# An attention and expert kernel on one core: warm-up matmuls and a rearranged opening, and two scalar-engine moves in every body

## The chip, the cores and the metric

The kernel runs on one core of a Trainium2 chip. The metric is the device time of one execution in microseconds (us); lower is better.

## What is computed

The input is x, 8 batches of 512 x 512 values in float32. Each batch goes through a conditioning product, an RWKV attention block, a residual and a stencil, and then a router that sends each token to one of 8 experts:

```python
xc = einsum('bct,bcd->bdt', x, weights[subjects])      # conditioning; xc is h below
h_prev = h shifted by one token
mixed_p = h + (h_prev - h) * maa_p                     # for p in v, k, r, g
v, k, r = mixed_v @ Wv.T, mixed_k @ Wk.T, mixed_r @ Wr.T
g = gelu(mixed_g @ Wg.T)
# 16 heads of 32, a scan over chunks with a decay table per head
y = (r @ k * Wmat) @ v + (r @ state) * wb
z = groupnorm(y) * ln_w + ln_b
x1 = x + (z * g) @ Wo.T
du = zX * lap_x(x1) + zY * lap_y(x1) + zR * x1 * (1 - x1)
out = x1 + expert(du) * gate                           # top-1 of 8 experts, two 512x512 layers
```

## The kernel before

The work is written out per engine, and every engine runs its own instructions in the order in which they are written. Semaphores are the only order between engines. There is no planner: the order in each engine's `body(b)` decides.

**Bodies.** `attention_bodies` unrolls ten bodies. Body b does three things at once: the projections and the attention of batch b (`now`), the end of the attention and the output product of batch b-1 (`before`), and, where `now` still holds, the stencil and router of batch b-2 (`lap`). So body 0 is the first, without a batch before it; body 1 has a batch before it and no stencil; the bodies 2 to 7 have all three.

**Precision.** A float32 product is made of three fast ones. Each operand is split into a high part, which ScalarE rounds off by a copy (`mix_high` writes `mix_hi`, `p_high` writes `p_hi`, `z_high` writes `z_hi`), and a low part, which VectorE gets by a subtraction (`mixed_low`, `p_low`, `z_low`). `split_product` then issues three matmuls (L457 to L459).

**Projections.** `project(b, p, ...)` runs over four tiles `tt` of the contraction and four banks `m`: 48 matmuls for each of p = V, K, R, G. Tile number t = 4p + tt of a body goes through five steps, two tiles at a time: `h_scaled(t)` on ScalarE (L851), `mixed_tile(t)` on VectorE (L1132), `mix_high(t)` on ScalarE (L861), `mixed_low(t)` on VectorE (L1138), and then TensorE. V fills the banks HIGH, and K, R and G all fill the banks LOW, so each of these waits bank by bank until ScalarE has moved the one before out (`proj_evac`, L900, four moves of a bank). K's first two banks also wait for `deviation(b-1, 2)` and `deviation(b-1, 3)` (L1045 a logarithm, L1047 an exponential), which read the variance of the batch before from those banks. After R, TensorE does `output_product(b-1)`, which waits for all four `z_low`, and then G.

**The order around the changed calls in bodies 2 to 7.** ScalarE: ..., `lap_factor(b-2, 0)`, `h_scaled` 6 and 7, `lap_factor(b-2, 1)` (L915), `z_high(b-1, 0)` (L1051), `mix_high(6)`, `deviation(b-1, 3)`, `mix_high(7)`, `proj_evac(V)`, the tiles 8 and 9, `z_high` 1 and 2, `h_scaled` 10 and 11, `proj_evac(K)`, ... VectorE: `mixed_tile` 6 and 7, `z_low(b-1, 0)` (L1296), `normalize(b-1, 2)`, `laplacian(b-2, 0)`, `mixed_low` 6 and 7, the tiles 8 and 9, `z_low` 1, `normalize(b-1, 3)`, tiles 10 and 11, `laplacian(b-2, 1)`, ..., `laplacian(b-2, 2)`, `z_low(b-1, 3)`.

**The opening.** SyncE issues the loads: x and the conditioning weights of batch 0, then the value weights `p_raw[PV_]` (L387, 1 MB), then seven small loads that count into `s_cst`, five that count into `s_cst2` (the last is `trash`, L402), then the other weights. TensorE starts with 16 float32 products of the conditioning (L747; each shows as two instructions). ScalarE waits for `s_cst`, then makes the decay tables by 16 + 1 + 4 + 1 exponentials (L823 to L829), then `p_high(PV_)` (L869), then the four `h_evac` (L835). VectorE waits for `s_cst2`, then takes the mean over each head's 32 columns off the value weights (L1429 to L1433), then `p_low(PV_)` (L1145). In body 0, `p_high` and `p_low` of the other weights stand between the tiles, and VectorE also finishes the tables: `tables(0)` (L1113) masks, `tables(1)` (L1119) adds the bonus.

Of the kernel before, what the change touches and what calls it, by code (L numbers as in the profile page):

```python
# [24 lines left out]
P = 128  # L25
B, T, D = 8, 512, 512
KT = D // P
# [12 lines left out]
RING = 4  # L40
EXP_LN, GELU = "natural_log_exp_and_others", "gelu_and_others"
# [55 lines left out]
def build(nc, x, subj, zxyr, wcond, maa, wproj, wo, decay_heads, decay_rows, bonus, ln_wb, router_w,  # L97
# [3 lines left out]
    with ctx:  # L101
# [118 lines left out]
        s_wp = [sem(f"s_wp{i}") for i in range(5)]  # L220
        s_resid = sem("s_resid")
# [146 lines left out]
        def _(sp):  # L368
# [21 lines left out]
            load_p(PV_)  # L390
# [14 lines left out]
            sp.wait_ge(s_plo, PR_ + 1)  # L405
# [48 lines left out]
        def _(pe):  # L454
# [36 lines left out]
            def output_product(b):  # L491
                pe.wait_ge(s_plo, 5)
# [250 lines left out]

            for r in range(KT):
# [7 lines left out]
            pe.wait_ge(s_init, 2)  # L752
# [62 lines left out]
        def _(act):  # L815
# [5 lines left out]
            act.wait_ge(s_tab, 2)  # L821
            for h in range(H):
                act.activation(decay[:, h % G, h // G, :], table_cst[:, C_LAG:C_LAG + P], ACT.Exp,  # L823
                               scale=rate_h[:, 1, h:h + 1]).then_inc(s_exp, 1)
            act.activation(kpow[:], rate_h[:, 1, :], ACT.Exp, scale=cst[:, C_TAIL:C_TAIL + 1]).then_inc(s_exp, 1)
            for g in range(KT):
                act.activation(rpow[:, g, :], table_cst[:, C_Q:C_Q + P], ACT.Exp,
                               scale=rate_p[:, 1, g:g + 1]).then_inc(s_exp, 1)
            act.activation(wpow[:], rate_p[:, 1, :], ACT.Exp, scale=float(P)).then_inc(s_exp, 1)  # L829
# [33 lines left out]
            def p_high(p):  # L863

                if p == PV_:
                    act.wait_ge(s_wv, 3)
                else:
                    act.wait_ge(s_wp[p], 16)
# [14 lines left out]
            def proj_evac(b, p, banks):  # L883
                if p == PG_:
                    act.preload_act_table_set(GELU)
                for m in range(KT):
                    act.wait_ge(s_proj, b.at(16, 4 * p + m + 1))
                    if m == 0:
                        if p == PV_:
                            wait(act, s_pv, b.at(16, 0))  # L890
                        if p == PR_:
                            act.wait_ge(s_plo, PG_ + 1)
# [37 lines left out]
            def body(b):  # L930
# [714 lines left out]
```

## Time and profile before

| | us |
|---|---|
| median of 3 runs | 1114.16 (1113.69 to 1114.81) |
| the profiled execution | 1114.38 |
| its span, first to last instruction | 1112.5 |
| TensorE busy | 977.8 (88% of the span) |
| VectorE busy | 722.0 (65%) |
| ScalarE busy | 501.6 (45%) |
| GpSimd busy | 192.3 (17%) |
| mean granted TensorE clock | 0.946 of full |

The profile is taken in one execution. Its span leaves out 1.9 us that lie around the instructions. Busy time says how much an engine worked, and not whether anything waited for it; where TensorE stood idle, and what ended that, is what the trace is asked for.

### The profile page before, as it was taken

The numbers are of one execution on the slowest core, as the hardware profiler recorded it, in microseconds if no ns is written. First come the engines' busy times: TensorE is split into PE (matmuls) and PEld (weight loads), VectorE is DVE, ScalarE is ACT, GpSimd is POOL, SyncE is SP. The second block draws the span as 40 slices with busy tenths as digits, with TensorE's granted clock in tenths as the row PEclk, the third lists the DMA queues.
The fourth block names the chain that finished last, engine by engine and source line by source line (L and its number), as shares of the span: only waits on it lengthen the run. The fifth ranks groups of instructions, "written<-read, shape, count | busy, mean of one in ns | idle before, by whom it ended". The sixth has DMA issues, their size and how long they took to land.

```text
span 1112.5 us, 18286 instructions
## 1 busy us (share of the span) xinstructions
PE 977.8 (88%) x7232; PEld 735.1 (66%) x7232; DVE 722.0 (65%) x1404; ACT 501.6 (45%) x806; POOL 192.3 (17%) x134
## 2 busy tenths in 40 slices
PE   6889999999999999999999899998575179999992
PEld 2665785677677667767766686677354168787882
DVE  3766844893886679388758938884865526575541
ACT  4753733662473366337335633653251034443530
POOL 0003010110200211011012102100303403333422
PEclk9899999999999999999999999998667589999997
DMA  7019203004101400320130023011152164758642
GB/s 264 19 54 360 83 19 115 1 5 161 46 1 63 147 1 1 128 82 1 48 134 31 0 96 115 1 39 58 39 189 95 43 241 86 237 110 256 108 56 38
DMA packets 39010, 99.33 MB, mean 89 GB/s; under 512 B 5922, under 2 KB 6178, under 8 KB 34834
## 3 DMA queue, kind: packets, MB, share of 16 engines
q1 hardware_dynamic: 30066, 70.82, 18.2%
q0 software_dynamic: 8864, 27.40, 9.9%
q8 instruction: 55, 0.90, 0.3%
q14 instruction: 25, 0.20, 0.1%
HBM read 58.23 MB, written 35.78 MB: 85 GB/s over the span
## 4 chain that ended last, share of the span: by engine, by line
PE 59%; DVE 14%; ACT 9%; issue 7%; DMA 7%; POOL 2%; SPq 1%; DVEq 0%; ACTq 0%; POOLq 0%
PE bank L457 13%; PE bank L459 12%; PE bank L458 12%; PE bank L466 8%; PE bank L550 3%; DMA w_raw<-in_w 3%; DMA xw<-in_wcond 3%; PE bank L582 2%; PE bank L641 2%; PE bank L627 2%; DVE mixed_even L1132 2%; DVE mix_lo L1138 2%; ACT mix_hi L861 2%; DVE mixed_odd L1132 1%; PE bank L649 1%
## 5 line engine op out<-in xcount | busy, mean ns | idle before, releaser
L457 PE MATMUL bank<-mix_hi,p_hi 128*128 128x512 f32 x384 | 157.2, 409 | 20.7 <-ACT kr L900 11.6
L459 PE MATMUL bank<-mix_hi,p_lo 128*128 128x512 f32 x384 | 150.8, 393 | 0.0
L458 PE MATMUL bank<-mix_lo,p_hi 128*128 128x512 f32 x384 | 150.4, 392 | 0.0
L466 PE MATMUL bank<-xw 128*128 128x512 f32 x224 | 104.8, 605 | 4.2 <-DMA xw<-in_wcond 4.2
L457 PEld LDWEIGHTS bank<-mix_hi,p_hi 128*128 128x128 f32 x384 | 72.7, 189 | 42.9 <-issue 14.7
L1262 DVE TENSOR_TENSOR att<-bank,decay 128x512 f32<-128x512 f32 x128 | 81.2, 680 | 22.3 <-PE bank L582 18.0
L1593 POOL DMA_INDIRECT out_rows<-res,tok_i x32 | 66.9, 2092 | 148.2 <-DVE res L1477 140.9
L1518 POOL TENSOR_TENSOR att<-x1h 128x512 f32<-128x512 f32 x28 | 43.1, 1549 | 250.6 <-DVE du L1167 158.3
L459 PEld LDWEIGHTS bank<-mix_hi,p_lo 128*128 128x128 f32 x384 | 72.4, 189 | 15.8
L1529 POOL TENSOR_TENSOR rdec<-kr,rpow 128x512 f32<-128x512 f32 x24 | 31.3, 1327 | 288.9 <-ACT zt L896 199.2
L458 PEld LDWEIGHTS bank<-mix_lo,p_hi 128*128 128x128 f32 x384 | 72.8, 189 | 12.7
L466 PEld LDWEIGHTS bank<-xw 128*128 128x128 f32 x224 | 39.7, 190 | 51.0 <-issue 41.0
L924 ACT ACTIVATE rdec<-bank 128x512 f32<-128x512 f32 x32 | 18.9, 596 | 109.2 <-PE bank L522 97.8
L1138 DVE TENSOR_TENSOR mix_lo<-mixed_odd,mix_hi 128x512 fp32r<-128x512 f32 x64 | 57.9, 905 | 14.9 <-ACT mix_hi L861 14.9
L1199 DVE TENSOR_TENSOR lg<-bank,rb_sb 128x32 f32<-128x32 f32 x8 | 1.5, 191 | 99.3 <-PE bank L550 99.3
L861 ACT ACTIVATE mix_hi<-mixed_even 128x512 fp32r<-128x512 f32 x64 | 40.4, 631 | 52.9 <-DVE mixed_even L1132 27.1
L851 ACT ACTIVATE mixed_even<-hs,maa_not 128x512 f32<-128x512 f32 x64 | 46.0, 718 | 39.8 <-DVE mix_lo L1138 39.6
L1132 DVE SCALAR_TENSOR_TENSOR mixed_even<-hs,maa_sb,mixed_even 128x512 f32<-128x512 f32 x64 | 52.7, 824 | 15.3 <-ACT mixed_even L851 15.1
L457 PE MATMUL bank<-wo_hi,z_hi 128*128 128x512 f32 x128 | 52.2, 408 | 8.5 <-issue 8.5
L457 PE MATMUL bank<-p_hi,mix_hi 128*128 128x512 f32 x128 | 54.4, 425 | 6.0 <-DVE mix_lo L1138 6.0
L1308 DVE SCALAR_TENSOR_TENSOR zt<-yc,lnwb,zt 128x128 f32<-128x128 f32 x128 | 56.5, 503 | 0.0
L1132 DVE SCALAR_TENSOR_TENSOR mixed_odd<-hs,maa_sb,mixed_odd 128x512 f32<-128x512 f32 x64 | 53.9, 843 | 1.0
(169 smaller groups left out, 2204.5 us busy)
## 6 DMA issues: line engine op xcount, KB each, us to landing
w_raw<-in_w SPq DMA_DIRECT2D x16, 1024.0 KB, 14.1
slots<-du POOLq DMA_DIRECT2D x8, 1032.0 KB
rows_sb<-slots SPq DMA_DIRECT2D x8, 1032.0 KB, 4.8
xw<-in_x SPq DMA_DIRECT2D x32, 256.0 KB, 2.9
xw<-in_wcond SPq DMA_DIRECT2D x32, 256.0 KB, 3.6
x1h<-in_x SPq DMA_DIRECT2D x8, 1024.0 KB, 4.9
out_rows<-x1h SPq DMA_DIRECT2D x8, 1024.0 KB
x1h<-x1h SPq DMA_DIRECT2D x16, 224.0 KB
```

The costliest lines, as they stand in the source:

```text
L457: pe.matmul(dst, lhs_hi, rhs_hi, start=start, stop=False)
L458: pe.matmul(dst, lhs_hi, rhs_lo, start=False, stop=False)
L459: return pe.matmul(dst, lhs_lo, rhs_hi, start=False, stop=stop)
L466: last = pe.matmul(dst[:], xw[:, 0, r, m * P:(m + 1) * P], xw[:, 1, r, :], start=r == 0, stop=r == KT - 1)
L851: act.activation(mixed[t % 2][:], hs[:, tt, 1:T + 1], ACT.Copy, scale=maa_not[:, p, tt:tt + 1]).then_inc(s_scaled, 1)
L861: act.activation(mix_hi[:, t % RING, :], mixed[t % 2][:], ACT.Copy).then_inc(s_mhi, 1)
L1132: dve.scalar_tensor_tensor(m, hs[:, tt, 0:T], maa_sb[:, p, tt:tt + 1], m, ALU.mult, ALU.add).then_inc(s_mixed, 1)
L1138: dve.tensor_tensor(mix_lo[:, t % RING, :], mixed[t % 2][:], mix_hi[:, t % RING, :].bitcast(F32), ALU.subtract).then_inc(s_mix, 1)
L1262: dve.tensor_tensor(att[:, i, :], HIGH[i][:], decay[:, i, :, :].rearrange("p h q -> p (h q)"), ALU.mult).then_inc(s_mask, 1)
L1308: dve.scalar_tensor_tensor(z_chunk(zt, c)[:, g], yc[:, c % 2, g * P:(g + 1) * P].rearrange("p (q r) -> p r q", r=KT), lnwb[:, 1, g:g + 1], ...
L1518: pool.tensor_tensor(lv_of(b)[:, n % 2, :], x1h[:, r, :], x1h[:, r + 2, :], ALU.add).then_inc(s_lv, 1)
L1593: pool.indirect_dma_start(out, bass.IndirectOffsetOnAxis(tok_i[:, e, r:r + 1], 0), res[:, e, r, :], None, compute_op=ALU.add).then_inc(s_a ...
```

## The change

In the opening: 28 small matmuls of a tile of ones go ahead of TensorE's first products. The value weights are loaded, centred and split in quarters, each with its own semaphore, and `project` waits for V's low part by quarters. ScalarE makes the decay tables inside body 0, after `mix_high(5)`, and no longer ahead of everything. In body 0 the `p_high` and `p_low` of R, G and the output weights come later, and `tables(0)` comes before tile 8 and no longer before tile 14. In all bodies, `deviation(b-1, 3)` stands before `z_high(b-1, 0)` and no longer after `mix_high(6)`, and `proj_evac(K)` stands before `h_scaled(10)` and no longer after `h_scaled(11)`.

```diff
             load_xw(Step(0, 0))
-            load_p(PV_)
+            for tt in range(KT):
+                sp.dma_start(p_raw[PV_][:, tt, :], wproj[PV_][tt * P:(tt + 1) * P, :]).then_inc(s_wpv[tt], 16)
...
             def project(b, p, banks, free, between=None):
-                pe.wait_ge(s_plo, p + 1)
+                if p != PV_:
+                    pe.wait_ge(s_plo, p)
                 for tt in range(KT):
+                    if p == PV_:
+                        pe.wait_ge(s_vlo, tt + 1)
...
+            pe.wait_ge(s_init, 2)
+            for n in range(WARM_UP):            # WARM_UP = 28
+                pe.matmul(HIGH[n % 4][:, 0:P], ones[:], ones[:], start=True, stop=True)
...
-            act.wait_ge(s_tab, 2)
-            for h in range(H):
-                act.activation(decay[...], table_cst[...], ACT.Exp, ...)
...
+            def decay_tables():
+                act.wait_ge(s_tab, 2)
+                for h in range(H):
+                    act.activation(decay[...], table_cst[...], ACT.Exp, ...)
...
-            p_high(PV_)
+            for tt in range(KT):
+                act.wait_ge(s_wv, 3 * tt + 3)
+                act.activation(p_hi[:, PV_, tt, :], p_raw[PV_][:, tt, :], ACT.Copy).then_inc(s_vhi, 1)
             for m in range(KT):
                 h_evac(Step(0, 0), m, LOW[m])
...
                     mix_high(b, 5)
                     if not before:
-                        p_high(PR_)
+                        decay_tables()
...
                     lap_factor(b - 2, 1)
                 if before:
+                    deviation(b - 1, KT - 1)
                     z_high(b - 1, 0)
                 if now:
                     mix_high(b, 6)
-                if before:
-                    deviation(b - 1, KT - 1)
-                if now:
                     mix_high(b, 7)
+                    if not before:
+                        p_high(PR_)
                     proj_evac(b, PV_, HIGH)
-                    if not before:
-                        p_high(PG_)
                     h_scaled(b, 8)
                     h_scaled(b, 9)
                     mix_high(b, 8)
                     mix_high(b, 9)
+                    if not before:
+                        p_high(PG_)
...
                 if now:
+                    proj_evac(b, PK_, LOW)
                     h_scaled(b, 10)
                     h_scaled(b, 11)
-                    proj_evac(b, PK_, LOW)
                     mix_high(b, 10)
                     mix_high(b, 11)
...
-                elif now:
-                    p_high(4)
...
                     mix_high(b, 15)
+                    if not before:
+                        p_high(4)
...
                     # VectorE, body
                     mixed_low(b, 5)
-                    if not before:
-                        p_low(PR_)
...
                     mixed_low(b, 7)
                     if not before:
-                        p_low(PG_)
+                        p_low(PR_)
+                        tables(0)
...
                     mixed_tile(b, 11)
+                if now and not before:
+                    p_low(PG_)
...
-                        p_low(4)            # before tile 12
-                        tables(0)           # before tile 14
...
                         tables(1)
+                        p_low(4)
...
-            dve.wait_ge(s_wp[PV_], 16)
-            dve.tensor_reduce(vmean, wv, ...); dve.tensor_scalar(...); dve.tensor_tensor(wv, wv, vmean, SUB)
-            p_low(PV_)
+            for tt in range(KT):
+                dve.wait_ge(s_wpv[tt], 16)
+                # the same three operations on the quarter [:, tt, :]
+            for tt in range(KT):
+                dve.wait_ge(s_vhi, tt + 1)
+                dve.tensor_tensor(p_lo[:, PV_, tt, :], p_raw[PV_][:, tt, :], p_hi[:, PV_, tt, :], SUB).then_inc(s_vlo, 1)
```

## Rows read from the trace of the kernel before

**Rows 1.** Waits of TensorE: us in total, times, longest us.

```profile
PE bank L457 <- ACT kr L900: 11.6, 8, 3.4
PE bank L457 <- ACT sq L1047: 9.0, 6, 1.5
```

**Rows 2.** Timeline of TensorE in a body with a stencil: start, us, [idle before].

```profile
416.36 0.50 PE L457 MATMUL bank<-mix_hi,p_hi 128*128 128x512 f32 x1 [1.52 <-ACT sq L1047]
...
421.26 0.47 PE L457 MATMUL bank<-mix_hi,p_hi 128*128 128x512 f32 x1
...
428.05 0.47 PE L457 MATMUL bank<-mix_hi,p_hi 128*128 128x512 f32 x1 [1.08 <-ACT kr L900]
...
440.88 0.47 PE L457 MATMUL bank<-wo_hi,z_hi 128*128 128x512 f32 x1 [1.39 <-issue]
```

**Rows 3.** Timeline of ScalarE in the same body.

```profile
413.94 0.62 ACT L1051 ACTIVATE z_hi<-zt 128x512 fp32r<-128x512 f32 x1
...
414.98 0.67 ACT L1045 ACTIVATE sq<-bank,eps 128x512 f32<-128x512 f32 x1
...
416.22 0.61 ACT L861 ACTIVATE mix_hi<-mixed_odd 128x512 fp32r<-128x512 f32 x1
...
427.33 2.04 ACT L900 ACTIVATE kr<-bank 128x512 f32<-128x512 f32 x4
```

**Rows 4.** Timeline of VectorE in the same body.

```profile
414.59 0.69 DVE L1296 TENSOR_TENSOR z_lo<-zt,z_hi 128x512 fp32r<-128x512 f32 x1 [0.43 <-ACT z_hi L1051]
...
420.50 0.68 DVE L1138 TENSOR_TENSOR mix_lo<-mixed_even,mix_hi 128x512 fp32r<-128x512 f32 x1
421.10 1.78 DVE L1138 TENSOR_TENSOR mix_lo<-mixed_odd,mix_hi 128x512 fp32r<-128x512 f32 x1
...
428.86 0.73 DVE L1132 SCALAR_TENSOR_TENSOR mixed_even<-hs,maa_sb,mixed_even 128x512 f32<-128x512 f32 x1
...
440.10 0.68 DVE L1296 TENSOR_TENSOR z_lo<-zt,z_hi 128x512 fp32r<-128x512 f32 x1
```

**Rows 5.** Timeline of the opening, SyncE's issues and TensorE.

```profile
5.97 0.43 SPq L387 DMA_DIRECT2D att<-in_wproj  x1
...
8.03 16.85 PE L747 MATMUL bank<-xw 128*128 128x512 f32 x32 [8.03 <-DMA xw<-in_wcond]
```

**Rows 6.** Timeline of the opening, VectorE and ScalarE.

```profile
17.95 4.79 ACT L823 ACTIVATE decay<-yc,rate_h 128x128 f32<-128x128 f32 x16 [0.32 <-DVE rate_p L1107]
...
18.63 2.29 DVE L1429 TENSOR_REDUCE sq<-att 128x64 f32<-128x2048 f32 x1 [0.71 <-DMA trash<-in_consts]
...
21.18 2.29 DVE L1433 TENSOR_TENSOR att<-att,sq 128x2048 f32<-128x2048 f32 x1
...
24.10 1.89 ACT L869 ACTIVATE p_hi<-att 128x2048 fp32r<-128x2048 f32 x1
...
27.81 0.72 ACT L851 ACTIVATE mixed_even<-hs,maa_not 128x512 f32<-128x512 f32 x1
```

**Rows 7.** Timeline of body 0, TensorE: V, R and G begin.

```profile
30.91 0.77 PE L457 MATMUL bank<-p_hi,mix_hi 128*128 128x512 f32 x1 [6.02 <-DVE mix_lo L1138]
...
56.23 0.47 PE L457 MATMUL bank<-mix_hi,p_hi 128*128 128x512 f32 x1 [1.71 <-ACT kr L900]
...
70.73 0.47 PE L457 MATMUL bank<-mix_hi,p_hi 128*128 128x512 f32 x1 [3.38 <-ACT kr L900]
```

**Rows 8.** Timeline of body 0, ScalarE and VectorE.

```profile
37.67 0.75 DVE L1132 SCALAR_TENSOR_TENSOR mixed_even<-hs,maa_sb,mixed_even 128x512 f32<-128x512 f32 x1
...
39.72 1.90 ACT L869 ACTIVATE p_hi<-x1h 128x2048 fp32r<-128x2048 f32 x1
...
65.40 3.31 DVE L1113 TENSOR_TENSOR decay<-decay,yc 128x128 f32<-128x128 f32 x16
```

**Rows 9.** By stretch: busy TensorE, weight loads, VectorE, ScalarE, GpSimd; granted clock; DMA.

```profile
72.00:75.00 3.00, 3.00 (x8) 2.32 (x7) 2.40 (x8) 1.85 (x3) 0.00 (x0) 0.50 0.00 0
...
56.20:67.20 11.00, 10.97 (x48) 8.93 (x48) 8.17 (x17) 8.06 (x12) 0.00 (x0) 1.00 0.00 1
```

More of the change, by code:

```diff
@@ L40 @@
 RING = 4
+WARM_UP = 28
 EXP_LN, GELU = "natural_log_exp_and_others", "gelu_and_others"
@@ L220, in build @@
         s_wp = [sem(f"s_wp{i}") for i in range(5)]
+        s_wpv = [sem(f"s_wpv{i}") for i in range(KT)]
+        s_vhi = sem("s_vhi")
+        s_vlo = sem("s_vlo")
         s_resid = sem("s_resid")
@@ L404, in _ @@
                 load_p(p)
-            sp.wait_ge(s_plo, PR_ + 1)
+            sp.wait_ge(s_plo, PR_)
             def body(b):
@@ L820, in _ @@
             act.activation(rate_p[:, 0, :], rate_p[:, 1, :], ACT.Exp).then_inc(s_exp, 1)
-            act.wait_ge(s_tab, 2)
-            for h in range(H):
[L823 to L829, printed above, removed]
+            def decay_tables():
+                act.wait_ge(s_tab, 2)
+                for h in range(H):
+                    act.activation(decay[:, h % G, h // G, :], table_cst[:, C_LAG:C_LAG + P], ACT.Exp,
+                                   scale=rate_h[:, 1, h:h + 1]).then_inc(s_exp, 1)
+                act.activation(kpow[:], rate_h[:, 1, :], ACT.Exp, scale=cst[:, C_TAIL:C_TAIL + 1]).then_inc(s_exp, 1)
+                for g in range(KT):
+                    act.activation(rpow[:, g, :], table_cst[:, C_Q:C_Q + P], ACT.Exp,
+                                   scale=rate_p[:, 1, g:g + 1]).then_inc(s_exp, 1)
+                act.activation(wpow[:], rate_p[:, 1, :], ACT.Exp, scale=float(P)).then_inc(s_exp, 1)
             def h_evac(b, m, src):
@@ L863, in p_high @@
             def p_high(p):
[L865 to L868, printed above, removed]
+                act.wait_ge(s_wp[p], 16)
                 act.activation(p_hi[:, p, :, :] if p < 4 else wo_hi[:], p_raw[p], ACT.Copy).then_inc(s_phi, 1)
-            p_high(PV_)
+            for tt in range(KT):
+                act.wait_ge(s_wv, 3 * tt + 3)
+                act.activation(p_hi[:, PV_, tt, :], p_raw[PV_][:, tt, :], ACT.Copy).then_inc(s_vhi, 1)
             for m in range(KT):
@@ L1354, in body @@
                 if now:
-                    if not before:
-                        p_low(4)
                     mixed_tile(b, 12)
@@ L1365, in body @@
                     mixed_low(b, 13)
-                    if not before:
-                        tables(0)
                     mixed_tile(b, 14)
@@ L1424, in _ @@
             dve.wait_ge(s_cst2, n_cst2)
[L1427 to L1434 removed]
+            for tt in range(KT):
+                wv = p_raw[PV_][:, tt, :].rearrange("p (h n) -> p h n", n=N)
+                dve.wait_ge(s_wpv[tt], 16)
+                dve.tensor_reduce(vmean[:, tt, :], wv, AX.X, ALU.add).then_inc(s_wv, 1)
+                dve.wait_ge(s_wv, 3 * tt + 1)
+                dve.tensor_scalar(vmean[:, tt, :], vmean[:, tt, :], 1.0 / N, None, ALU.mult).then_inc(s_wv, 1)
+                dve.wait_ge(s_wv, 3 * tt + 2)
+                dve.tensor_tensor(wv, wv, vmean[:, tt, :].unsqueeze(2).to_broadcast([P, H, N]), ALU.subtract).then_inc(s_wv, 1)
+            for tt in range(KT):
+                dve.wait_ge(s_vhi, tt + 1)
+                dve.tensor_tensor(p_lo[:, PV_, tt, :], p_raw[PV_][:, tt, :], p_hi[:, PV_, tt, :].bitcast(F32),
+                                  ALU.subtract).then_inc(s_vlo, 1)
             for t in (0, 2):
```

13 lines of the change are left out of this document (3 added, 10 removed).

## The prediction

> **What bounds the kernel now.** The first view is the page's busy time, which the table above repeats: TensorE works 88% of the span, so a saved microsecond counts where TensorE waits and nowhere else. The second is the view of waits [rows 1]. Two of its lines belong to this change: TensorE waits six times for `deviation`'s exponential, 1.5 us each, and eight times for the move of a bank of K or R. The third is TensorE's timeline. Body 1 has no pause in its projections. Each of the six bodies 2 to 7 has the same three, and rows 2 show one of these bodies: 1.52 us inside K's first tile, 1.08 us ahead of R, 1.39 us ahead of the output product. The remaining pauses of the two lines lie in body 0: 1.71 us ahead of R and 3.38 us ahead of G, and ahead of V an idle 6.02 us [rows 7].
>
> The change goes for these pauses. So the question is which chain stands right behind each. For that I read ScalarE's and VectorE's timelines beside TensorE's in one such body [rows 3, 4].
>
> ScalarE: `z_high(b-1, 0)` starts at 413.94, and `deviation` at 414.98. Its two operations end just after the next one starts at 416.22, and K's second bank starts at 416.36. VectorE: it waits 0.43 us for that `z_high`, does `z_low` at 414.59, then a normalization and a stencil step, and reaches the low part of tile 6 at 420.50, done at 421.18. TensorE takes up tile 6 at 421.26. So the pause of 1.52 us costs nothing by itself: tile 6 arrives 0.08 us before it is used, and without the pause TensorE would wait for tile 6 instead. From 414.59 to the last `z_low` at 440.10, done at 440.78, VectorE has no idle time over 0.2 us in the timeline, and the output product starts 0.1 us later, at 440.88 [rows 2, 4]. (The view writes "issue" there, but the program's wait is for the fourth `z_low`.) In this stretch VectorE is the bound, and it hangs on `z_high(b-1, 0)`.
>
> **The moves in all bodies.** `deviation(b-1, 3)` comes ahead of `z_high(b-1, 0)`. The two operations occupy ScalarE for 416.22 - 414.98 = 1.24 us. They now start at 413.94, end near 415.2, and K's second bank can start at 416.36 - 1.04 = 415.32: the pause shrinks from 1.52 to 0.48 us. But `z_high` starts at 415.18 and not at 413.94, and behind it wait `z_low` and everything that VectorE does after it. Tile 6 is ready at 421.18 + 1.24 = 422.42. TensorE gets there at 421.26 - 1.04 = 420.22 and waits 2.3 us. K ends 1.2 us later than before. Tile 7, at 421.10 before and 1.78 us long, also moves by 1.24 and still comes before the 2.7 us of tile 6's matmuls are done.
>
> `proj_evac(K)` comes ahead of `h_scaled` 10 and 11. The first bank of K is ready 2.0 us before K ends, so ScalarE could move it while K runs, and the 1.08 us ahead of R would go. But ScalarE comes to it only after the `z_high` of chunk 2, which is 1.24 us later; with two `h_scaled` of 0.6 us less ahead of it, it starts at 427.33 as before, and R starts at 428.05 as before. From K's later end at 427.9 that is a pause of 0.1 us. R gains nothing, since its third tile, 10, comes from VectorE 1.24 us later. The four moves last 2.04 us; `h_scaled(10)` ends 0.7 us behind them, at 430.0, and VectorE wants it at 428.86 + 1.24 = 430.10. That fits by 0.1 us, so this move costs nothing more. The last `z_low` comes 1.24 us later, and so does the output product. Behind it no chain of VectorE's presses: it stands idle ahead of the residual, so nothing gives the time back and nothing adds to it. I take 1.24 us for each of six bodies, **+7.4 us**. Bounds: 1.0 (if a stretch of VectorE closes up by its small gaps) and 1.7 (if `h_scaled(10)` comes late by some tenths), so 6 to 10 us. Body 1 has slack: its projections ran without a pause, tile 6 there lies some microseconds ahead of its use, and I take 0.
>
> **The opening.** Three more issues of SyncE at 0.43 us and a little between them [rows 5] put every small load up to 1.5 us later. VectorE's mean starts when `trash` has landed, at 18.63 [rows 6]. I take +1.0 us (bounds 0, if the issues only fill time in which the transfers queue anyway, and 1.5), so 19.6. The mean took 23.47 - 18.63 = 4.84 us in whole pieces. In quarters it has 4 x (0.68 + 0.2 + 0.68) = 6.24 us, with 0.68 us for 512 elements [rows 4]. ScalarE's last `p_high` quarter ends 0.6 us after that, at 26.5. Before, `p_high` ended at 24.10 + 1.89 = 25.99, and the first `h_scaled` started 1.82 us behind it, at 27.81, and V 3.10 us behind that. So V now starts at 26.5 + 1.8 + 3.1 = 31.4 and not at 30.91, **+0.5 us** (bounds -0.5 and +1.0). The tables are no longer ahead of this chain, but VectorE's later and longer mean is, and takes their place.
>
> [...]
>
> The warm-up changes nothing on this chain. TensorE's first products run from 8.03 for 16.85 us [rows 5] and have long ended when ScalarE moves their banks behind 25.99. Even at half the time they would not free it earlier. Their clock is lost again in the idle time ahead of V. From above: 56 small instructions at a quarter of 16.85/32 = 0.53 us are 7.4 us, which ends when the data land; at half of 0.53 each (if the weight loads set the pace) 14.8 us, the products end at 33, and V is some 6 us late. I take the former, since the moving part is a quarter.
>
> **Body 0.** The tables take ScalarE 24.10 - 17.95 = 6.15 us and now start where `p_high(R)` did, at 39.72 [rows 8]; they end at 45.87. `h_scaled(6)` 0.72, then from `mixed_tile` to the operation behind the pair 39.72 - 37.67 = 2.05: 48.6. `p_high(R)` 1.90: 50.5. VectorE: `p_low` 2.29 and `tables(0)` 3.31: 56.1. Tiles 8 and 9, 2.05: 58.2. `p_high(G)` 1.90: 60.1. First bank of K moved and R started, 0.72 as in rows 2 and 3: 60.8; successive operations overlap by about 0.1 us, so 60.5. Before, R started at 56.23 [rows 7]: **+4.3 us**. R and G then each take 11.0 us [rows 9]. `tables(0)` no longer stands ahead of tile 14, so R's banks are moved while R ends, and the 3.38 us ahead of G go: **-3.4 us**. The granted clock was 0.50 for 3.0 us after that pause [rows 9], a loss of 1.5 us in G; the new pause of about 5.9 us ahead of R loses the same in R, so that cancels. `tables(1)` and `p_low` of the output weights follow tile 15 and have the 11 us of G to hide in; their 6.6 us would come onto the path only if tile 15 came later than 4 us into G. Body 0 and opening together: +0.5 + 4.3 - 3.4 = **+1.4 us** (bounds -1 and +3.5).
>
> **The sum.** The profiled execution's 1114.38 (span 1112.5) + 7.4 + 1.4 = 1123.2. The median of the runs is 0.2 lower, so I forecast 1123.0. With the bounds, this case reaches from 1119 to 1127.5.
>
> **Rivals.**
>
> *The pauses really go* (the other side). If the chain from `z_high` over VectorE to tile 6 doesn't bind, each body gains 1.04 + 1.08 = 2.1 us, six 12.7, and with body 0's +1.4 the time is 1102.9. It decides at one point: tile 6 must be ready at 420.2, which is 1.0 us earlier than in rows 4. For it: rows 1 show the waits as TensorE's, and the two moves aim at both. Against it: VectorE waited for just this `z_high` and has no gap behind it.
>
> *No effect in the bodies.* VectorE's stretch takes up the 1.24 us, for instance because the operations that share time with GpSimd's, such as the one of 1.78 us in rows 4, fall differently. Body 0 alone is left: 1115.6. Against it: GpSimd's step there is released by the stencil step, which moves along.
>
> *The clock falls in the longer pause.* A pause of 3.38 us cost the full clock [rows 7, 9], one of 1.71 us did not. The new one at tile 6 is 2.3 us. If it falls, K ends 1.5 us later. R has 1.2 us of slack against tile 10, but K's banks are moved later, `h_scaled(10)` comes 0.8 us late, and VectorE with it: 6 x 0.8 = 4.8, so 1127.8. The Trainium skill ("TensorE: Matmul & The Clock Gate", Part 1) has the throttled state as the default that activity releases, and that speaks for a fall.
>
> *The warm-up overruns*, by the bound above: +6, 1129.0.
>
> **Chances.** Forecast 0.60; pauses go 0.15; no effect 0.10; clock falls 0.10; overrun 0.05. A measurement of this kernel tells 0.2%, 2.2 us, from no change. Faster: 0.16 (the first rival and an edge of the second). Within 0.2%: 0.11 (most of the second and the forecast's low edge). Slower: 0.73. The range from 1113 to 1129 leaves out the first rival and about a twentieth besides, some 0.2 in all; the forecast's own is 1119 to 1127.5.
>
> **What would show it.** Right: in the bodies 2 to 7 the pause inside K's first tile is near 0.5 us, a new one of some 2.3 us stands ahead of K's third tile and ends with `mix_lo`, the one ahead of R is nearly gone, and the output product starts 1.2 us later after V's start; in body 0, TensorE waits about 6 us ahead of R and not ahead of G. Wrong: no pause at K's third tile, or ScalarE's tables running beside a TensorE that doesn't wait.

## The result, and the profile of the changed kernel

| | before | after |
|---|---|---|
| median of 4 runs each, us | 1114.49 (1113.69 to 1115.55) | 1133.98 (1133.72 to 1134.36) |
| ratio | | 1.0176 [1.0161, 1.0191] |
| span of the profiled execution, us | 1112.5 | 1132.3 |

The kernel became 19.5 us slower. The forecast was 8.8 us slower, within 1113 to 1129: the side is right, and the size lies outside the range.

The busy times on the changed kernel's page of the profile have TensorE busy for longer than before:

```profile
PE 991.3 (88%) x7288; PEld 748.1 (66%) x7288; DVE 723.7 (64%) x1416; ACT 503.9 (45%) x809; POOL 192.4 (17%) x134
```

The 56 warm-up instructions account for some of that (8.8 us, below). The other 4.7 us of 991.3 - 977.8 = 13.5 are, on balance, old instructions that took longer. The mean granted clock fell from 0.946 to 0.940.

The view of waits of TensorE in the changed kernel (total, times, longest), with L462 to L464 for what was L457 to L459:

```profile
PE bank L462 <- DVE mix_lo L1150: 25.5, 13, 7.0
...
PE bank L462 <- ACT kr L912: 5.4, 1, 5.4
...
PE bank L462 <- ACT sq L1059: 2.9, 6, 0.5
PE bank L635 <- issue: 2.7, 1, 2.7
```

Against [rows 1]: the six waits for `deviation` fell from 1.5 to 0.5 us each, and the waits for ScalarE's moves of K and R fell from eight to one. Thirteen waits for `mixed_low` stand in their place, where there was one, of 6.0 us. Two more waits differ: the one at L558, for the last router products, is 5.5 us and was 4.2, and L635, a small product of the attention, did not wait at all.

**Where the 19.8 us of span came from.** I cut the span at two places that TensorE's timeline shows in every run: the start of V in body 2, and the router products (L558, before L550) in body 8 that wait for ScalarE. In the changed kernel they start at 209.12 and 833.28 us, before at 204.21 and 816.87. The table below has all the profiled executions, each cut the same way, as differences from the kernel before; its second line is called bodies 2 to 8 below.

| stretch, us | before | after | x1 | x2 | x3 | x4 | x5 | x6 | x7 | x8 | x9 | x10 | x11 | x12 |
|---|---|---|---|---|---|---|---|---|---|---|---|---|---|---|
| opening, bodies 0 and 1 | 204.2 | +4.9 | +1.8 | +0.5 | +0.6 | +6.9 | +0.3 | +6.0 | +0.9 | +2.5 | -3.2 | +13.8 | +1.6 | -3.0 |
| body 2 to the router in body 8 | 612.7 | +11.5 | +10.8 | +7.9 | -0.5 | -0.5 | +10.7 | +0.2 | -11.3 | -7.4 | -0.3 | -0.6 | +0.6 | -18.3 |
| the rest, experts above all | 295.6 | +3.4 | +2.8 | +1.4 | +1.8 | +1.7 | +2.7 | +3.4 | +0.8 | +0.7 | +2.8 | +1.1 | +2.0 | 0.0 |

The last line matters for all readings below: no kernel here changes the code of the experts, and yet this stretch lies between 0.0 and 3.4 us above the one execution of before. The first line has the same spread: x1, x2, x3, x7 and x8 have the old opening, and stand 0.5 to 2.5 us above the one execution of before. So a single profile can't tell a difference of 2 us by its length; a short stretch of it, instruction by instruction, can.

**A body.** TensorE's timeline of the changed kernel in body 4, every wait of the projections, answers to [rows 2]:

```profile
424.22 0.50 PE L462 MATMUL bank<-mix_hi,p_hi 128*128 128x512 f32 x1 [0.48 <-ACT sq L1059]
...
431.35 0.50 PE L462 MATMUL bank<-mix_hi,p_hi 128*128 128x512 f32 x1 [2.04 <-DVE mix_lo L1150]
...
444.91 0.50 PE L462 MATMUL bank<-mix_hi,p_hi 128*128 128x512 f32 x1 [0.76 <-DVE mix_lo L1150]
...
452.03 0.47 PE L462 MATMUL bank<-wo_hi,z_hi 128*128 128x512 f32 x1 [1.39 <-issue]
```

ScalarE and VectorE in the same body answer to [rows 3, 4]:

```profile
422.83 0.67 ACT L1057 ACTIVATE sq<-bank,eps 128x512 f32<-128x512 f32 x1
...
424.07 0.61 ACT L1063 ACTIVATE z_hi<-zt 128x512 fp32r<-128x512 f32 x1
```

```profile
424.72 0.69 DVE L1308 TENSOR_TENSOR z_lo<-zt,z_hi 128x512 fp32r<-128x512 f32 x1 [1.66 <-ACT z_hi L1063]
...
430.61 0.68 DVE L1150 TENSOR_TENSOR mix_lo<-mixed_even,mix_hi 128x512 fp32r<-128x512 f32 x1
...
451.25 0.68 DVE L1308 TENSOR_TENSOR z_lo<-zt,z_hi 128x512 fp32r<-128x512 f32 x1
```

`z_high` starts 424.07 - 422.83 = 1.24 us behind `deviation`. VectorE's wait for it was 0.43 us and is 1.66: 1.23 more. From `z_low` to the low part of tile 6 VectorE takes 430.61 - 424.72 = 5.89 us (5.91 before), and from there to the last `z_low` 20.64 us (19.60 before). So VectorE carries the late `z_high` unchanged to tile 6, where TensorE waits 2.04 us. Up to there the chain holds as it was foretold; the 1.04 us more on the way to the last `z_low` are the next point.

**The clock behind the pause.** That last 1.0 us of body 4 comes with the granted clock, here by stretch in the changed kernel (the columns of [rows 9]). First a stretch in body 2 behind a pause of 2.09 us at the same place, then two in bodies 3 and 4:

```profile
234.00:238.00 4.00, 4.00 (x19) 3.14 (x18) 4.00 (x12) 3.69 (x8) 0.00 (x0) 1.00 0.02 4
```

```profile
330.00:334.00 4.00, 4.00 (x11) 3.14 (x12) 3.71 (x5) 2.79 (x5) 1.00 (x1) 0.57 0.00 0
434.00:436.00 2.00, 2.00 (x6) 1.59 (x5) 1.84 (x4) 1.75 (x4) 0.00 (x0) 0.51 0.00 0
```

In body 2 the engine stayed at 2.4 GHz. In bodies 3 and 4 it dropped to about half, 1.2 GHz, behind a pause of the same length. The two waits of K and R, tile 6 to tile 10, tell it without the clock's column. In body 2 they start at 229.56 and 242.10:

```profile
229.56 0.50 PE L462 MATMUL bank<-mix_hi,p_hi 128*128 128x512 f32 x1 [2.09 <-DVE mix_lo L1150]
...
242.10 0.50 PE L462 MATMUL bank<-mix_hi,p_hi 128*128 128x512 f32 x1 [1.25 <-DVE mix_lo L1150]
```

That is 12.54 us, against 444.91 - 431.35 = 13.56 in body 4: 1.0 us more. It happened in bodies 3, 4 and 6. Bodies 2, 5 and 7 stayed fast.

ScalarE's timeline of body 4 shows how the slow K reaches VectorE's chain. `proj_evac(K)` (L912) waits for K's last products, and `h_scaled(10)` (L864) stands behind it:

```profile
436.69 2.66 ACT L912 ACTIVATE kr<-bank 128x512 f32<-128x512 f32 x4 [0.38 <-PE bank L464]
439.25 0.71 ACT L864 ACTIVATE mixed_even<-hs,maa_not 128x512 f32<-128x512 f32 x1
```

From tile 6's first product to `h_scaled(10)` it is 439.25 - 431.35 = 7.90 us here, and 236.34 - 229.56 = 6.78 in body 2, where the clock stayed up.

**Body 0 and 1.** TensorE's timeline of the changed kernel from its start to the pause in body 0's attention, its notable rows, answers to [rows 5, 7]. The two instructions at 89.46 end the first conditioning product of batch 1, which stands in body 0's attention:

```profile
1.10 8.79 PE L754 MATMUL bank<-ones 128*128 128x128 f32 x56 [1.10 <-DVE base L1111]
9.73 13.90 PE L759 MATMUL bank<-xw 128*128 128x512 f32 x32
...
30.64 0.77 PE L462 MATMUL bank<-p_hi,mix_hi 128*128 128x512 f32 x1 [7.01 <-DVE mix_lo L1150]
...
60.91 0.77 PE L462 MATMUL bank<-mix_hi,p_hi 128*128 128x512 f32 x1 [5.43 <-ACT kr L912]
...
89.46 1.12 PE L471 MATMUL bank<-xw 128*128 128x512 f32 x2 [0.84 <-DMA xw<-in_wcond]
...
110.19 0.85 PE L635 MATMUL bank<-rdec,state 32*32 32x128 f32 x23
113.75 0.48 PE L635 MATMUL bank<-rdec,state 32*32 32x128 f32 x9 [2.72 <-issue]
114.17 5.40 PE L471 MATMUL bank<-xw 128*128 128x512 f32 x8
```

That place is 0.8 us later than before (88.63), so in these two executions all of the rearranged opening and body 0 costs 0.8. (In x1, x2, x3, x7 and x8, with the old opening, it lies at 89.2 to 91.3, so this isn't told from nothing.) Then, inside a group of 32 small products that wait for nothing new, TensorE stands still for 2.72 us, and the conditioning product behind it takes 5.40 us and not 3.70. From 89.46 to V of body 1 at 121.36 it is 31.90 us. Before it was 27.23, and it is 27.2 in every other kernel that has no such pause, so this stretch can be told to a tenth: +4.7. Body 1 then is 0.6 us shorter, as it waits less for x. Together that is +4.1, and none of it was in the sum.

The router products in body 8 of the changed kernel:

```profile
833.28 1.85 PE L558 MATMUL bank<-rw_sb,rdec 128*128 128x8 f32 x8 [5.48 <-ACT rdec L936]
```

That wait was 4.15 us before. Body 8 has no projections, but it has a batch before it, so `deviation(7, 3)` now stands ahead of `z_high(7, 0)` there too: +1.3.

So the 19.8 us are 0.8 (opening and body 0), 4.1 (the pause and slow product behind it), 7.4 (six bodies at 1.24), 3.0 (clock in three bodies), 0.2 of smaller things less (the bodies 2 to 7 together are +10.2; the kernel before had lost 1.1 us of its own in body 5, to a longer wait for x), 1.3 (body 8) and 3.4 (experts).

### The profile page after: what moved, and what is told of

It is laid out like the page before. It is cut to its first block, busy times and chain, and to the rows that moved or that the text cites. A ratio compares the mean times of both kernels' runs of the same rounds, so it can differ in the third digit from the quotient of the medians.

```text
span 1132.3 us, 18439 instructions
## 1 busy us (share of the span) xinstructions
PE 991.3 (88%) x7288; PEld 748.1 (66%) x7288; DVE 723.7 (64%) x1416; ACT 503.9 (45%) x809; POOL 192.4 (17%) x134
## 4 chain that ended last, share of the span: by engine, by line
PE 59%; DVE 16%; ACT 7%; DMA 7%; issue 7%; POOL 2%; SPq 2%; ACTq 0%; DVEq 0%; POOLq 0%
PE bank L462 13%; PE bank L464 12%; PE bank L463 12%; PE bank L471 8%; PE bank L558 3%; DMA w_raw<-in_w 3%; DMA xw<-in_wcond 3%; PE bank L590 2%; PE bank L649 2%; PE bank L635 2%; DVE mixed_even L1144 2%; DVE zt L1320 1%; DVE mixed_odd L1144 1%; ACT mix_hi L874 1%; DVE mix_lo L1150 1%
## 5 line engine op out<-in xcount | busy, mean ns | idle before, releaser
L462 PE MATMUL bank<-mix_hi,p_hi 128*128 128x512 f32 x384 | 158.8, 413 | 26.8 <-DVE mix_lo L1150 18.5
L464 PE MATMUL bank<-mix_hi,p_lo 128*128 128x512 f32 x384 | 152.5, 397 | 0.0
L462 PEld LDWEIGHTS bank<-mix_hi,p_hi 128*128 128x128 f32 x384 | 73.9, 192 | 48.7 <-DVE mix_lo L1150 23.6
L464 PEld LDWEIGHTS bank<-mix_hi,p_lo 128*128 128x128 f32 x384 | 73.5, 191 | 16.3
L864 ACT ACTIVATE mixed_even<-hs,maa_not 128x512 f32<-128x512 f32 x64 | 46.1, 721 | 49.5 <-DVE mix_lo L1150 49.4
L462 PE MATMUL bank<-p_hi,mix_hi 128*128 128x512 f32 x128 | 54.8, 428 | 7.0 <-DVE mix_lo L1150 7.0
L462 PE MATMUL bank<-wo_hi,z_hi 128*128 128x512 f32 x128 | 52.1, 407 | 8.5 <-issue 8.5
L1320 DVE SCALAR_TENSOR_TENSOR zt<-yc,lnwb,zt 128x128 f32<-128x128 f32 x128 | 56.5, 504 | 0.0
L462 PE MATMUL bank<-xt_hi,w_hi 128*128 128x512 f32 x128 | 51.5, 402 | 4.7 <-DVE xt_lo L1475 4.7
```

The source lines that it names most:

```text
L462: pe.matmul(dst, lhs_hi, rhs_hi, start=start, stop=False)
L464: return pe.matmul(dst, lhs_lo, rhs_hi, start=False, stop=stop)
L864: act.activation(mixed[t % 2][:], hs[:, tt, 1:T + 1], ACT.Copy, scale=maa_not[:, p, tt:tt + 1]).then_inc(s_scaled, 1)
L1320: dve.scalar_tensor_tensor(z_chunk(zt, c)[:, g], yc[:, c % 2, g * P:(g + 1) * P].rearrange("p (q r) -> p r q", r=KT), lnwb[:, 1, g:g + 1], ...
```

## The experiments

Each set of runs had its own runs of the kernel before on the same chip: 1116.77 us (13 runs) for x1 to x4, 1117.08 (9) for x5, x6, x7 and x8, and 1114.51 (15) for x9 to x12. Every ratio is to the kernel before of its own set.

### x1: the two moves alone

```diff
# kernel before
+deviation(b - 1, KT - 1)
 z_high(b - 1, 0)
 mix_high(b, 6)
-deviation(b - 1, KT - 1)
 mix_high(b, 7)
...
+proj_evac(b, PK_, LOW)
 h_scaled(b, 10)
 h_scaled(b, 11)
-proj_evac(b, PK_, LOW)
```

> The kernel before with the two ScalarE moves of all bodies and nothing of the opening. VectorE's chain binds: each of the bodies 2 to 7 is 1.24 us longer, and 1.0 us more in each one in which the clock falls in the pause at K's third tile; so +7.4 us and up to +13, and a pause of about 2 us ahead of K's third tile. Rival, the loss of the changed kernel comes from its opening and what that shifts: within 1 us of before.

Measured: 1130.01 us, ratio 1.0133 [1.0103, 1.0163]. TensorE's waits of this kernel, the rows of the moved calls:

```profile
PE bank L457 <- DVE mix_lo L1136: 25.5, 13, 7.0
...
PE bank L457 <- ACT sq L1045: 2.8, 6, 0.5
```

They are those of the whole change within 0.1 us. The moves alone cost more than the whole forecast. Bodies 2 to 8 are 10.8 us longer: 6 x 1.24 + 1.3 = 8.7, and 3.0 by the clock, which fell here in bodies 2, 4 and 6 (13.5 us from tile 6 to tile 10 in each, 12.5 in the others), less the 1.1 us of x that only the kernel before lost in body 5.

### x2 and x3: each move alone

```diff
# x2: only
+deviation(b - 1, KT - 1)
 z_high(b - 1, 0)
 mix_high(b, 6)
-deviation(b - 1, KT - 1)
```

> Only the deviation ahead of z_high(b-1, 0); K's banks are moved where they were. VectorE's chain binds: +7.4 us or more, as in the run with both moves, since the other move is worth nothing. Rival, the later h_scaled 10 and 11 behind K's banks make the loss: about 0, or a gain of 1.04 us in each of six bodies, -6 us.

```diff
# x3: only
+proj_evac(b, PK_, LOW)
 h_scaled(b, 10)
 h_scaled(b, 11)
-proj_evac(b, PK_, LOW)
```

> Only proj_evac(K) ahead of h_scaled 10 and 11. VectorE's chain binds: R starts 1.1 us earlier in each body 2 to 7, its third tile waits 1.1 us more, and the time is the same within 1 us. Rival, TensorE's pauses are the cost: 1.08 us less in each of six bodies, -6.5 us. Rival, the later h_scaled: +2 us or more.

Measured: x2 1125.49, ratio 1.0088 [1.0071, 1.0105]; x3 1116.75 (10 runs), ratio 1.0007 [0.9995, 1.002]. Alone, the move of `deviation` costs 7.9 us in the bodies, and the move of K's banks nothing. TensorE's timeline of x3 in body 2 shows why:

```profile
236.54 0.50 PE L457 MATMUL bank<-mix_hi,p_hi 128*128 128x512 f32 x1 [1.27 <-DVE mix_lo L1138]
...
243.67 0.47 PE L457 MATMUL bank<-wo_hi,z_hi 128*128 128x512 f32 x1 [1.39 <-issue]
```

The pause ahead of R is gone, and a pause of 1.27 us stands inside R, for tile 10 from VectorE. The wait changed its name and kept its length.

The two do not simply add up: 0.88% and 0.07% are less than the 1.33% of both together in x1. The 10 us behind tile 6's pause tell what is missing. In x2, bodies 3 and 4:

```profile
325.20:335.20 10.00, 8.92 (x38) 7.12 (x39) 9.71 (x19) 8.42 (x15) 1.10 (x1) 1.00 0.01 2
425.50:435.50 10.00, 9.97 (x37) 8.05 (x38) 9.72 (x19) 8.40 (x15) 1.13 (x1) 0.83 0.01 2
```

The clock fell in x2 as well, in bodies 2, 4, 5 and 7, and those bodies are no longer than the others: V to V, body 3 takes 100.34 us and body 4 100.08. ScalarE's timeline of x2 in body 4:

```profile
430.39 0.71 ACT L851 ACTIVATE mixed_even<-hs,maa_not 128x512 f32<-128x512 f32 x1
...
431.62 2.04 ACT L900 ACTIVATE kr<-bank 128x512 f32<-128x512 f32 x4
```

Here `h_scaled(10)` stands ahead of K's banks and doesn't feel the slow K. K's late end only fills the 1.07 us that TensorE waits ahead of R in body 3. With the banks moved first, as in x1 and the changed kernel, the same fall delays `h_scaled(10)`, VectorE behind it and the output product, by 1.0 us. So the second move is free while the clock stays up, and costs 1.0 us in each body in which it falls: the traces of x1 and x2 differ by 2.9 us in the bodies, for three such bodies.

### x4: the opening alone

The whole change without the two moves in the bodies (both orders of x1 as before).

> The changed kernel with the two ScalarE moves taken back: only the opening and body 0. If the parts add up: +0.8 us at the end of body 0's projections as in the changed kernel, then the pause of 2.7 us in body 0's attention with a fallen clock behind it, +4, and the changed kernel's later loss behind body 7 as far as it isn't the moves': +5 to +9 us. Rival, the pause in the attention and the losses at the end belong to the moves' timing: +1 us.

Measured: 1123.25, ratio 1.0071 [1.0046, 1.0097]. Bodies 2 to 8 are as before (-0.5). Nearly all of it lies in the first stretch (+6.9), which again has the pause in the small products, in the timeline of x4:

```profile
115.92 0.48 PE L635 MATMUL bank<-rdec,state 32*32 32x128 f32 x9 [3.12 <-issue]
```

It stands nine instructions ahead of the end of its group, exactly as in the changed kernel. From the end of the first conditioning product of batch 1 to V of body 1 it takes 32.3 us, 5.1 more than before.

### x5: the whole change without the warm-up

```diff
-WARM_UP = 28
+WARM_UP = 0
```

> The changed kernel with no warm-up matmuls at all. If the pause of 2.7 us in from_state of body 0 comes from where TensorE's instructions lie (the 28 matmuls shift all that follow), it is gone or elsewhere, and with it the fallen clock behind it: 4 us less than the changed kernel, 1130; TensorE's first products end later and nothing waits for them. Rival, the pause comes from the timing of body 0: it stays at the same matmul, and the time stays within 1 us of the changed kernel.

Measured: 1128.22, ratio 1.0105 [1.0082, 1.0128], beside 1.0176 of the whole. The row `L635 <- issue` is not in the list of waits, and from the end of the first conditioning product of batch 1 to V of body 1 it takes 27.23 us, as before. Without the warm-up, the rest of the opening does not make that pause.

### x6: the warm-up alone, and x11: four matmuls fewer

```diff
# x6: kernel before, and
+pe.wait_ge(s_init, 2)
+for n in range(WARM_UP):    # x6: 28, x11: 24
+    pe.matmul(HIGH[n % 4][:, 0:P], ones[:], ones[:], start=True, stop=True)
```

> The kernel before with the 28 warm-up matmuls and nothing else. By the place of the instructions: the same pause of about 3 us in from_state, 9 matmuls ahead of its end, while GpSimd's zeros fill the DMA engines, and a fallen clock behind it: +4 us. Rival, the warm-up is free: within 1 us of before.

> As the run with the warm-up alone, with 24 matmuls for 28, which is 8 matmul instructions and 8 weight loads less. If the pause lies at a fixed place of TensorE's instructions, it comes 8 matmul instructions later: not 7 ahead of from_state's end but at the first of the conditioning product behind it. Rival: it stays at the same matmul.

Measured: x6 1121.64 (6 runs), ratio 1.0049 [1.003, 1.0068]; x11 one run, 1118.61. TensorE's timelines, first of x6, then of x11:

```profile
111.17 0.95 PE L628 MATMUL bank<-rdec,state 32*32 32x128 f32 x25
114.79 0.65 PE L628 MATMUL bank<-rdec,state 32*32 32x128 f32 x7 [2.67 <-issue]
```

```profile
109.97 0.70 PE L467 MATMUL bank<-xw 128*128 128x512 f32 x1
112.83 3.27 PE L467 MATMUL bank<-xw 128*128 128x512 f32 x7 [2.16 <-issue]
```

The warm-up alone makes the pause. In x6 it comes with 7 of the 32 small products still to go. (In the changed kernel and x4 it was 9, and 9 was expected; `project` of V has three more waits there, and no run tests whether that makes the difference.) In x11 it comes one instruction into the product behind them, so 7 + 1 = 8 instructions further on in the program. And x11 has 4 float32 matmuls fewer at the start, which are 4 x 2 = 8 instructions in the trace. So by this one run the pause stands at a fixed number of instructions from the program's start, and not at a place in the algorithm. In x11 it also lasts only 2.16 us, and the product behind it keeps its speed.

### x10: the same warm-up, GpSimd's zeros later

In the first body GpSimd issues ten transfers of 1 MB of zeros. They move from body 0 to body 1, behind its two `r_decay`; the warm-up is that of x6.

> The kernel before with the 28 warm-up matmuls, and with GpSimd's zeros stored in body 1, behind its r_decay(b, 2), and no longer in body 0. If the pause of 2.7 us in from_state of body 0 is instructions that arrive late through full DMA engines, it is gone there, and with it most of the 4.5 us that the warm-up costs (unless another fetch in body 1 falls into the zeros). Rival, the place of the instructions alone makes it: the pause stays at the same matmul, +4.5 us against before.

Measured: 1132.09, ratio 1.0167 [1.0144, 1.019]. There is no pause in the small products, though the instructions stand where they stood in x6: to V of body 1 it takes 27.23 us. The time as a whole missed the expectation by far. The loss has another place, body 1 with 101.6 us against 88.4: the zeros now collide with the loads of x, in x10's waits,

```profile
PE bank L467 <- DMA xw<-in_wcond: 11.5, 10, 4.8
```

and so its time is no measure of the warm-up. What the experiment tells is the one thing: the pause needs both the shift in the instructions and the full DMA engines.

### x7: `z_low(b-1, 3)` ahead of the stencil step

```diff
# VectorE, kernel before
+z_low(b - 1, 3)
 laplacian(b - 2, 2)
-z_low(b - 1, 3)
```

> The kernel before with the last z_low(b-1, 3) ahead of laplacian(b-2, 2) on VectorE. VectorE's chain binds: the output product no longer waits 1.39 us behind R, but starts as R ends: -1.4 us in each of six bodies, -8 us. Rival, the pause marked issue ahead of the output product has another cause: 0.

Measured: 1104.78, ratio 0.9894 [0.9862, 0.9926]. TensorE's timeline of x7 in body 2, the end of R and the start of the output product:

```profile
242.26 0.40 PE L459 MATMUL bank<-mix_hi,p_lo 128*128 128x512 f32 x1
242.49 0.39 PE L457 MATMUL bank<-wo_hi,z_hi 128*128 128x512 f32 x1
```

The pause of 1.39 us there, which the profile writes down as "issue", is gone: it was the wait for the fourth `z_low`, as the prediction read it from the program. Bodies 2 to 8 give back 11.3 us, all of it in the six bodies 2 to 7: the wait of 4.15 us at the router in body 8 is unchanged. That is 1.7 to 1.9 us a body, and 2.5 in body 5, where the kernel before had waited longer for x.

### x8: the opposite of the change

```diff
# ScalarE, kernel before: z_high goes ahead, and behind it what VectorE doesn't wait for
+z_high(b - 1, 0)
 h_scaled(b, 6); h_scaled(b, 7)
+deviation(b - 1, KT - 1)
+lap_factor(b - 2, 0)
 mix_high(b, 6); mix_high(b, 7)
...                      # lap_factor(b - 2, 1) behind proj_evac(V)
# VectorE: z_low(b - 1, 0) ahead of mixed_tile 6 and 7
# and proj_evac(K) ahead of h_scaled(10), as in x3
```

> The kernel before with ScalarE's order z_high(b-1, 0), h_scaled 6 and 7, deviation(b-1, 3), lap_factor(b-2, 0), mix_high 6 and 7, proj_evac(V), lap_factor(b-2, 1), with proj_evac(K) ahead of h_scaled(10), and z_low(b-1, 0) ahead of mixed_tile(6) on VectorE. VectorE's chain binds: everything behind z_low comes 1.2 us earlier, deviation no longer stops K: -1.2 us in each of six bodies, -7 us, where the changed kernel lost as much. Rival, the chain does not bind: within 1 us.

Measured: 1108.97, ratio 0.993 [0.9908, 0.9953]. TensorE's timeline of x8 in body 2:

```profile
224.74 0.50 PE L457 MATMUL bank<-mix_hi,p_hi 128*128 128x512 f32 x1 [0.40 <-DVE mix_lo L1138]
```

With `deviation` and `z_high` both early, the wait at tile 6 is 0.40 us where the changed kernel has 2.09. Bodies 2 to 8 gain 7.4 us, where delaying `z_high` lost 7.9 in x2. The edit moves several calls at once, so the gain isn't parted among them.

### x9: tables(0) behind tile 15

```diff
# VectorE, body 0, kernel before
-tables(0)
 mixed_tile(b, 14)
...
+tables(0)
 tables(1)
```

> The kernel before with tables(0) moved behind tile 15, ahead of tables(1), and nothing else. If VectorE's 3.3 us of tables(0) ahead of tile 14 make the pause of 3.4 us ahead of G in body 0, the pause goes, and the fallen clock behind it: -5 us. Rival, the gain is taken by the next wait (tables(1), masks, or the transfer ahead of body 1): 0 to -2 us.

Measured: 1111.12 (10 runs), ratio 0.997 [0.9958, 0.9982]. TensorE's timeline of x9 in body 0, at G:

```profile
69.00 0.47 PE L457 MATMUL bank<-mix_hi,p_hi 128*128 128x512 f32 x1 [0.34 <-ACT kr L900]
```

The 3.38 us ahead of G ([rows 7]) are 0.34 with one line moved, and the first conditioning product of batch 1 ends 3.4 us earlier, at 85.23 where 88.63 stood. From the start of V (31.86) to there it is 53.4 us against 57.7, so 4.3 less: the pause, and by the size of it some of the clock that it had cost. (x1 to x3, x6 to x8, x10 and x11, with the old opening and `tables(0)` where it was, took 56.5 to 59.2.) V itself began 0.95 us later in this execution. The gain stays in the first stretch (-3.2 of the table). The median is 3.4 us lower, between the 5 expected and the rival's 2.

### x12: x7, x8 and x9 together

> The kernel before with z_high and z_low early, the last z_low ahead of laplacian(b-2, 2), and tables(0) behind tile 15; nothing of the changed opening. If the parts add up: -7, -10 and -5, about -20 us. If two of them share a wait, or R's third tile is next to bind: -15 us.

Measured: 1093.85 (5 runs), ratio 0.9826 [0.9807, 0.9845], faster than both kernels. TensorE's waits of x12:

```profile
PE bank L457 <- DVE mix_lo L1138: 16.0, 13, 6.1
...
PE bank L457 <- ACT kr L900: 2.6, 2, 2.1
```

Bodies 2 to 8 are 18.3 us shorter, 2.4 to 3.5 in each of the six bodies 2 to 7, and the engines have the same instructions as before. The three ratios add up to a gain of 2.06%, and together they give 1.74%. What is left at the two places of the change's own pauses is 0.4 us at tile 6 and 1.2 at tile 10.

## Why the prediction went wrong in size

**Right: what bounds the bodies.** "In this stretch VectorE is the bound, and it hangs on `z_high(b-1, 0)`." x2 and x3 part the two moves as the sum did, as far as the clock stays up (one costs 1.24 us a body, the other nothing), and x7, x8 and x12 turn the same chain round and gain. In the bodies where the clock stayed up, the new waits are 2.09 at tile 6 (2.3 foretold) and 0.48 in K's first tile (0.48). R did not gain, because of tile 10. The rival "the pauses really go" needed tile 6 a microsecond earlier and is refuted. So is "no effect in the bodies": VectorE's stretch took up nothing.

**Right: body 0.** TensorE waits ahead of R (5.43 us, about 5.9 foretold) and not ahead of G; R starts at 60.91, where 30.91 + 0.5 and the chain gave some 61.0. The whole costs 0.8 us, where 1.4 stood; kernels with the old opening spread by more than that.

**Wrong inside it: the start of VectorE's mean.** The step said "I take +1.0 us ... so 19.6". It started at 18.83, 0.2 later and not 1.0, in the timeline of VectorE of the changed kernel:

```profile
18.83 0.69 DVE L1440 TENSOR_REDUCE sq<-att 128x16 f32<-128x512 f32 x1 [0.38 <-DMA trash<-in_consts]
```

Three more issues stand ahead of the small loads, and yet the one of `trash` is issued 0.8 us earlier than before (13.94 and 14.72), since one issue that had taken 2.01 us in the kernel before, that of `rate_h`, is short:

```profile
9.50 0.43 SPq L398 DMA_DIRECT2D rate_h<-in_decay_heads  x1
...
13.94 0.43 SPq L407 DMA_DIRECT2D trash<-in_consts  x1
```

The change did not do this. In the ten other kernels with the old loads the issue of `rate_h` takes 0.5 to 0.7 us too, so the 2.01 belong to the one execution of before. And in these ten VectorE's mean starts anywhere from 18.57 to 20.45 us, in the three with the new loads at 18.72 to 19.27. The step took a spread between executions, 1.9 us wide, for something that three issues shift, and no run shows a shift. The mean itself took 6.2 us in quarters, as worked out. V began 0.3 us earlier than before and not 0.5 later.

**Wrong: the warm-up at nothing.** "The warm-up changes nothing on this chain" is true of the chain that I followed, the first products and V. The bound from above was close too: 56 instructions took 8.79 us (7.4 foretold). They end at 9.9, the first products follow directly behind them, and nothing later waited, as these end at 23.6. But the sum costed only their time, not that they are instructions. 56 more of them ahead of everything put each later instruction of TensorE 56 places further on. One such place then lies at 110 to 114 us, where GpSimd's zeros fill the DMA engines: the view of the DMA queues of the changed kernel, from 100 to 110 us (packets, MB, share of 16 engines):

```profile
q0 software_dynamic: 568, 4.17, 101.0%
q8 instruction: 1, 0.02, 0.6%
```

x5 (no warm-up: no pause), x6 (warm-up alone: pause), x11 (8 instructions fewer: 8 instructions further on) and x10 (same instructions, DMA engines free: no pause) fit one reading: TensorE's instructions come by DMA, and one block of them came late behind the zeros. The second row above is the view's name for such packets. This queue moved 56 packets in each of the five kernels with a warm-up, and 55 in each of the nine without, so it serves TensorE. The Trainium skill ("Runtime: NRT & Kernel Launch", section "Instruction fetch mechanics") says that each engine has a small memory of instructions, which its sequencer refills over a DMA queue of its own in blocks of 256 instructions. The trace agrees: 56 packets for the 14,576 instructions of TensorE that the changed kernel's page counts are 260 each. The same section has this fetch mostly hidden; here 2.7 us of it are not, and the measurement decides.

The packets' times bear the reading out. Counted from the end of the first conditioning product of batch 1 (90.45 us in x6, 89.18 in x10, with the same instructions), the packets come at 2.0, 13.4 and 22.0 us in x6, behind the zeros, and at 2.0, 9.7 and 18.3 in x10, without them. So the third comes 3.6 us later in x6, just behind 21.7, where TensorE stops. In all four kernels with the pause TensorE goes on 2.3 to 2.4 us behind such a packet. No row names the packet as what TensorE waited for, so this last link is inferred. What it costs: x6 says 0.49% = 5.5 us for the warm-up alone, and the difference of the whole to x5, 1.76 - 1.05 = 0.71%, says 7.9. In the changed kernel's trace 4.7 us lie in that one stretch; where the rest of the 7.9 comes from is not shown.

The granted clock in and behind the pause of the changed kernel:

```profile
110.00:115.00 5.00, 2.28 (x46) 1.29 (x35) 5.00 (x11) 1.09 (x2) 0.00 (x0) 1.00 1.00 394
115.00:120.00 5.00, 5.00 (x9) 1.92 (x7) 0.28 (x1) 0.40 (x1) 0.00 (x0) 0.66 0.60 232
```

The warm-up itself brought the first products from 16.85 to 13.90 us, a gain that nothing waited for. The clock is gone again when V starts, as foretold: it was 0.50 from 30.6 to 36.0 us.

**Mis-sized: the bodies, +7.4.** They cost 11.5 us. Two terms were missing. Body 8 was left out: I had listed "six bodies 2 to 7" by the pauses of the projections, and did not ask where else `deviation` and `z_high` stand side by side (+1.3). The rival "the clock falls in the longer pause", given 0.10, came true in half the bodies, at 1.0 us each and not 0.8 (+3.0), and by the path that it named: K's banks moved later, `h_scaled(10)` late, and VectorE with it. That path exists only with the second move, as x2 shows, so the step "this move costs nothing more" failed wherever the clock fell. The forecast and this rival were not exclusive, and as an either-or they had too little chance between them: the forecast should have held a part of the clock's fall. By the Trainium skill ("TensorE: Matmul & The Clock Gate", Part 1) throttled is the default state, which activity releases. The trace shows a fall behind three of the six pauses.

**Not foreseen: the experts, +3.4.** Their code is unchanged. By stretch, the kernel before, the changed one and x3, each over the 11 us in which the experts begin behind an idle time of 27 us:

```profile
895.00:906.00 11.00, 9.20 (x42) 7.91 (x43) 3.16 (x8) 2.28 (x4) 0.00 (x0) 0.87 1.04 398
```

```profile
911.00:922.00 11.00, 9.01 (x31) 7.61 (x32) 3.25 (x8) 2.39 (x4) 0.00 (x0) 0.56 1.04 399
```

```profile
895.00:906.00 11.00, 9.39 (x33) 7.87 (x34) 3.25 (x8) 2.39 (x4) 0.00 (x0) 0.57 1.04 397
```

The clock was 0.87 before and 0.56 after, with 42 and 31 matmuls done in the same time. x3 shows the same 0.57, though at its start it lies within 0.1 us of the kernel before. So this isn't caused by the change as such. Over the first 11 us of the experts the clock was 0.86 to 0.88 in five of the fourteen traces (before, x7, x8, x10, x12) and 0.58 to 0.62 in the other nine. From there to the end it took 217.1 to 218.5 us in the five and 218.9 to 221.1 in the nine. One trace per kernel can't tell whether this goes with the program or with the execution, and what decides it stays open. It adds up to 3.4 us here, for which the sum had no term, and which a range should hold.

**What is not settled.** x1 and x4 sum to 2.04% and the whole is 1.76% [1.61, 1.91]; with their intervals of 0.3 and 0.25 this is no contradiction. Why the clock fell in bodies 3, 4 and 6, and not in 2, 5 and 7, whose pauses are as long, no run tells. It isn't the body: it fell in 2, 4 and 6 in x1 and x5, and in 2, 4, 5 and 7 in x2.

## What to carry to other kernels

A pause is closed at the engine whose chain ends last, and not at the instruction that the wait names: find in the other engine's timeline what becomes ready when the pause would be gone, and if that is within some tenths of a microsecond, moving the named releaser only renames the wait. The way to gain was to move the head of that chain forward (`z_high`) and work that nobody waits for out of its tail. Two moves can be priced apart and still meet: the second here is free as long as the pause that the first makes doesn't bring the clock down. Count an added instruction also as an instruction: these warm-up matmuls cost no time where they stood, but shifted all later instructions against the DMA traffic. And compare with more than one execution of before: what looks like an effect of the change may be a chance of that one.

## What the runs showed of the hardware

- TensorE stood still for 2.2 to 3.1 us with no wait in the program (the changed kernel, x4, x6, x11). The place moved by 8 instructions when the program ahead of it had 8 fewer (x6, x11), and the pause was gone when the same instructions ran with the DMA engines free (x10).
- A packet of the queue called "instruction" came 3.6 us later behind the zeros than without them (x6, x10), and TensorE went on 2.3 to 2.4 us behind such a packet in all four kernels with the pause.
- A pause of 2.04 us cost the full clock in body 4, and one of 2.09 us did not in body 2 of the same execution. Over the changed kernel, x1, x2 and x5 the clock fell behind 13 of 24 such pauses of 2.0 to 2.1 us. Where `h_scaled(10)` hung on K's banks, the loss was 1.0 us.
- The last small load's operation started anywhere from 18.57 to 20.45 us in eleven kernels with the same loads ahead of it.
- The experts' first matmuls behind an idle time of 27 us ran at a mean clock of 0.86 to 0.88 in five traces and 0.58 to 0.62 in nine, with the same code at that place.
